# Two seams of a transformer block reordered, and the unit-matrix turns of TensorE left out

## The edit

Three things. The table of unit-matrix turns is emptied. The output projection, residual, statistics and norm of virtual batch `NV - 2` leave the last step of the heads for the list of the first seam, where they stand behind the rotation of the first window tile; the norm itself goes from GpSimd (`norm`) to VectorE (`norm_last`), and GpSimd keeps the store. In layer 1's MLP, the turn of layer 2's first batch (`window_first(1)`) goes behind the first up-projection of the last batch, into banks 6 and 7, and the first tile's query-key product and rotation (`window_fill(1)`) go ahead of the last batch's down-projection (`mpart`).

```diff
     (54, "wqk", (0, 0, 0)), (54, "wqk", (0, 0, 1)),
-    (54, "proj", (NV - 2, 0)), (54, "res", (NV - 2, 0)), (54, "stats", (NV - 2, 0)), (54, "rstd", (NV - 2, 0)), (54, "norm", (NV - 2, 0)),
-    (55, "proj", (NV - 2, 1)), (55, "res", (NV - 2, 1)), (55, "stats", (NV - 2, 1)), (55, "rstd", (NV - 2, 1)), (55, "norm", (NV - 2, 1)),
...
+LAST_PROJECTION = (
+    (-2.03, "proj", (NV - 2, 0)), (-2.03, "res", (NV - 2, 0)), (-2.03, "stats", (NV - 2, 0)),
+    (-2.02, "proj", (NV - 2, 1)), (-2.02, "res", (NV - 2, 1)), (-2.02, "stats", (NV - 2, 1)),
+    (-1.72, "rstd", (NV - 2, 0)), (-1.71, "rstd", (NV - 2, 1)), (-1.31, "norm_last", (NV - 2, 0)), (-1.30, "norm_last", (NV - 2, 1)),
+    (-0.90, "norm", (NV - 2, 0)), (-0.39, "norm", (NV - 2, 1)),
 )
...
-        seam += [(when, (kind, NV - 1) + part) for when, kind, part in LAST_BATCH] + [(3.0, ("load_mlp", 0))]
+        seam += [(when, (kind, NV - 1) + part) for when, kind, part in LAST_BATCH] + [(when, (kind,) + part) for when, kind, part in LAST_PROJECTION] + [(3.0, ("load_mlp", 0))]
...
         if n == NB:
-            out += [("mpart", L, NB - 1, i) for i in range(4)]
+            out += (window_fill(1) if L == 0 else []) + [("mpart", L, NB - 1, i) for i in range(4)]
...
-            if L == 0 and kind == "mtail" and b == NB - 1:
-                out += window_first(1) + window_fill(1)
+            if L == 0 and (kind, b) + part == ("mup", NB - 1, 0):
+                out += window_first(1)
...
 WARM = {
-    ("rope", 0, 0, 0): (7, 10),
-    ("val", 0, 0): (4, 18),
-    ("amax", 0, 1, 0): (6, 6),
-    ("wqk", 0, 1, 0): (2, 12),
-    ("wqkt", 0, 0, 0): (2, 13),
-    ("wqk", 0, 2, 0): (2, 6),
-    ("wqk", 1, 2, 0): (3, 13),
-    ("wqkt", 1, 1, 0): (3, 13),
-    ("wqk", 1, 3, 0): (3, 6),
 }
...
-                use(("wtr",) + a[:2] + (half,), (6 if a[1] else 0) + half)
+                use(("wtr",) + a[:2] + (half,), (6 if a[0] or a[1] else 0) + half)
...
             def norm_last(vb, half):
-                b, T = NB - 1, LNT[:, half]
-                dve.wait_ge(sem["rstd"], 2 * NV - 1 + half)
+                b, T = vb % NB, LNT[:, half]
+                dve.wait_ge(sem["rstd"], 2 * vb + 1 + half)
+                if vb < NV - 1:
+                    dve.wait_ge(sem["normed"], 2 * vb + half)
...
-                m.then_inc(sem["normed_last"], 1)
+                m.then_inc(sem["normed" if vb < NV - 1 else "normed_last"], 1)
...
             def norm(vb, half):
...
-                if vb < NV - 1:
+                if vb < NV - 2:
```

More of the change, by code:

```diff
@@ L90 @@
     (54, "wqk", (0, 0, 0)), (54, "wqk", (0, 0, 1)),
-    (54, "proj", (NV - 2, 0)), (54, "res", (NV - 2, 0)), (54, "stats", (NV - 2, 0)), (54, "rstd", (NV - 2, 0)), (54, "norm", (NV - 2, 0)),
-    (55, "proj", (NV - 2, 1)), (55, "res", (NV - 2, 1)), (55, "stats", (NV - 2, 1)), (55, "rstd", (NV - 2, 1)), (55, "norm", (NV - 2, 1)),
 ) + tuple((35 + k if k < 4 else 41 + k, "split_qkv", (0, k)) for k in range(10)) + (
     (53, "ot_out", (NV - 1, 2)), (53, "collect", (NV - 1, 0)),
+)
+LAST_PROJECTION = (
[3 more added lines that the diff above has]
+    (-0.90, "norm", (NV - 2, 0)), (-0.39, "norm", (NV - 2, 1)),
 )
@@ L126, in head_stages @@
     out += [("load_x", 2), ("load_bias",)]
-    last = {(kind,) + part for _, kind, part in LAST_STEP} | {(kind, NV - 1) + part for _, kind, part in LAST_BATCH} | set(LAST_HEADS)
+    last = {(kind,) + part for _, kind, part in LAST_STEP + LAST_PROJECTION} | {(kind, NV - 1) + part for _, kind, part in LAST_BATCH} | set(LAST_HEADS)
     places = {}
```

## The computation

```python
x = _layernorm(x + _L0_attn_ref(x, L0_attn_w_qkv, L0_attn_w_proj))
x = _layernorm(x + _L0_xattn_ref(x, ctx_1024, ctx_1024, Wq, bq, Wk, bk, Wv, bv, Wo, bo))
x = _layernorm(x + _L0_ffn_ref(x, wqkv, q_scale, k_scale, wo, ln_g, ln_b, w1, b1, w2, b2))

def _layer(x, wqkv, qs, ksc, wo, lg, lb, w1, b1, w2, b2):   # twice, inside _L0_ffn_ref
    q, k, v = jnp.split(shift_token(x) @ wqkv, 3, axis=-1)  # then split into heads
    q, k = rotary_xpos(l2norm(q) * qs, l2norm(k) * ksc)
    x = x + local_attention(q, k, v) @ wo
    h = shift_token(x)
    h = (h - mu) / jnp.sqrt(var + 1e-05) * lg + lb
    a, g = jnp.split(h @ w1 + b1, 2, axis=-1)
    return x + (a * gelu(g)) @ w2 + b2
```

## Where the time went without the edit

| what | value |
|---|---|
| median of 3 runs | 2047.09 us (2046.86 to 2048.8) |
| the profiled execution | 2047.91 us, span 2046.1 us, granted clock 0.981 |
| busy: TensorE, VectorE, ScalarE, GpSimd | 1953.4, 1650.6, 1525.4, 1249.7 us |
| turns of the unit matrix | 97, median 273 ns each (overlapped), first at 7.1 us, last at 1487.1 us |
| one tile's query-key product (`wqk`, L823) at 859.29 us | 3.43 us |
| the same at 887.22 us | 5.15 us |
| the same at 901.50 us | 3.40 us |

### Profiler output for the unedited kernel

The page is one execution under the profiler, slowest core; times in us unless marked ns, Lnnn a source line. Parts: engine busy times, 40 slices in busy tenths (PEclk is TensorE's granted clock), DMA queues, the critical chain, the costliest instruction groups (busy, mean ns, idle before and its releaser), DMA issues. The chain is left out here.

```text
span 2046.1 us, 55498 instructions
## 1 busy us (share of the span) xinstructions
PE 1953.4 (95%) x19773; PEld 1421.1 (69%) x19773; DVE 1650.6 (81%) x3927; ACT 1525.4 (75%) x3610; POOL 1249.7 (61%) x1184
## 2 busy tenths in 40 slices
PE   6999999999999999879999998999889999989997
PEld 5545555555555554458889887888678888888887
DVE  7888888988888889679999995664389999975775
ACT  2688888888888888738999887544289998884443
POOL 3445566544445443677888774554278877766775
PEclk9899999999999999989999999999899999999999
DMA  4233433333333334301000001100100000001211
GB/s 140 85 112 118 118 108 118 124 118 120 119 120 131 130 130 137 122 33 56 8 3 3 3 28 38 47 16 1 44 2 8 8 3 3 18 7 47 78 49 45
DMA packets 93639, 132.90 MB, mean 65 GB/s; under 512 B 13888, under 2 KB 45120, under 8 KB 93376
## 3 DMA queue, kind: packets, MB, share of 16 engines
q1 hardware_dynamic: 90816, 120.97, 18.3%
q0 software_dynamic: 2560, 8.39, 1.1%
HBM read 47.14 MB, written 29.89 MB: 38 GB/s over the span
## 5 line engine op out<-in xcount | busy, mean ns | idle before, releaser
L1248 DVE TENSOR_REDUCE MX<-PS 128x1 f32<-128x512 f32 x1024 | 641.3, 682 | 89.2 <-PE PS L718 85.7
L1059 ACT ACTIVATE PT<-PS 128x512 f32<-128x512 f32 x1024 | 553.6, 619 | 93.0 <-PE PS L731 90.1
L731 PE MATMUL PS<-QS,KS 64*128 64x512 f32 x1024 | 365.5, 436 | 3.3 <-ACT PT L1059 1.6
L718 PE MATMUL PS<-KS,QS 64*128 64x512 f32 x1024 | 353.0, 433 | 5.9 <-DMA KS<-HL 1.0
L731 PEld LDWEIGHTS PS<-QS,KS 64*128 64x128 f32 x1024 | 164.0, 185 | 245.4 <-issue 200.8
L747 PE MATMUL PS<-PT,VP 128*17 128x512 f32 x2048 | 269.5, 598 | 2.0 <-ACT OT L1066 1.2
L1629 POOL TENSOR_TENSOR PB<-PB,RC 128x512 f32<-128x512 f32 (+1 forms) x192 | 182.5, 959 | 135.9 <-DVE RC L1379 135.9
L1123 ACT ACTIVATE PB<-PB,NMf 128x256 f32<-128x256 f32 (+1 forms) x512 | 242.1, 491 | 0.0
L823 PE MATMUL PS<-WQ,XT 64*128 64x512 f32 x1536 | 218.0, 417 | 15.3 <-DVE RB L1333 8.9
L1369 DVE CUSTOM_DVE_ANT_0 PB<-PS,mk,RN 128x256 f32<-128x256 f32 (+1 forms) x512 | 203.8, 444 | 2.3 <-PE PS L894 1.9
L718 PEld LDWEIGHTS PS<-KS,QS 64*128 64x128 f32 x1024 | 168.2, 186 | 50.2 <-issue 38.8
(11 more groups left out here) (198 smaller groups left out, 4638.9 us busy)
## 6 DMA issues: line engine op xcount, KB each, us to landing
od<-OT SPq DMA_DIRECT2D x64, 256.0 KB, 2.7
QS<-HL SPq DMA_DIRECT2D x96, 128.0 KB
KS<-HL SPq DMA_DIRECT2D x96, 128.0 KB
QS<-HL SPq DMA_DIRECT2D x48, 256.0 KB
KS<-HL SPq DMA_DIRECT2D x48, 256.0 KB
OC<-od SPq DMA_DIRECT2D x32, 256.0 KB
OC<-rs SPq DMA_DIRECT2D x32, 256.0 KB
X<-x SPq DMA_DIRECT2D x8, 512.0 KB, 4.0
```

What stands on the lines that cost most here:

```text
L718: pe.matmul(PS[:, bank, :], QS[rows, s, h // 2, qt * P:(qt + 1) * P], KS[rows, s, h // 2, :], start=True, stop=True).then_inc(fills("amax" ...
L731: pe.matmul(PS[:, bank, :], KS[rows, s, pair, kt * P:(kt + 1) * P], QS[rows, s, pair, :], start=True, stop=True).then_inc(fills("score", v ...
L1059: act.activation(PT[:, kt % 2, 2 * i + half], PS[:, TURNS["score", vb, g, kt, half, i][0], :], ACT.Exp).then_inc(drains("score", vb, g, kt ...
L1248: dve.tensor_reduce(MX[:, vb % 2, h // 8, qt, c:c + 1], PS[:, TURNS["amax", vb, h, qt][0], :], AX, ALU.max).then_inc(drains("amax", vb, h, ...
```

## Expected

TensorE was taken to bound the kernel, busy for 1953.4 of 2046.1 us. Savings of 2.7 + 6.5 + 1 - 2 = 8.2 us gave a forecast of 2039 us, range 2033 to 2045.5.

## Timing with the edit

New time over old: 0.9965, so close to no change.

The changed kernel takes 2040.91 us in the median of 7 runs (2036.71 to 2041.68) against 2047.16 us before (7 runs, 2046.83 to 2048.8). The ratio is 0.9965, with a 95% interval of 0.9953 to 0.9976: 6.3 us less by the medians.

A forecast was written before the change was run, and what follows sets the result against it.

The forecast's parts named there:

- First seam: Last head into the first window tiles: moving batch NV-2's projection and putting its norm on VectorE saves 2.7 us.
- Second seam: Layer 1's MLP into layer 2's windows: early turn and product return 4.5 us idle, about 2 us slow product; sum 6.5.
- The unit-matrix turns: Mostly in waits: dropping the thirteen at 1473.35 us gains about 1 us; lost clock elsewhere is charged 2 us.
- The charge for the start: At the kernel's start and behind 1483 us, the dropped turns may have held the clock up: 2 us charged for both.

## Looking back

### Why the prediction was right, and where it was off

The main cause: the reordering of the second seam, from the MLP of layer 1 to the windows of layer 2, closed two waits of TensorE (2.1 and 3.4 us) and let the two products behind them run at the full clock. Alone, with all unit-matrix turns kept, it took the kernel from 2047.33 to 2038.46 us (ratio 0.9951, 0.9936 to 0.9966). The moved projection in the first seam adds a little (alone: ratio 0.9984, 0.9973 to 0.9994), and leaving the turns out takes part of it back. The prediction was 2039 us, the measured time is 2040.91 us. The way was right; that the number came so close is in part luck, as two terms of the sum were off against each other.

- **First seam, predicted 2.7 us.** The projection was to leave the path of the last head's products, and the norm was to free GpSimd. Both are seen: the reciprocal on VectorE came 1.5 us sooner and the turn of queries and keys 2.4 us sooner, released by VectorE's rotation instead of GpSimd. Alone, the move was worth 1.8 us by the medians, and the interval (1.2 to 5.5 us) holds the 2.7. In the profiled execution of the changed kernel a product at 900.43 us that was in part at the low clock (5.14 us instead of 3.40) gave some of it back. In the kernel with the same first seam, and turns in the second seam alone, that product took 3.38 us, so the order doesn't force it.
- **Second seam, predicted 6.5 us, too small.** I expected 4.5 us of idle time and 2 us of slow product. Between the traces both waits went completely, 2.1 us ahead of the first product and 3.4 us ahead of the second, and both products came up to the full clock (4.83 to 3.41 us and 5.91 to 3.44 us). That makes 5.5 + 3.9 = 9.4 us, and the reordering alone measured 8.9 us by the medians. The sum had left out the first product, which was slow as well (1.4 us), and it took 4.5 us of the idle time for no stated reason, where all of it went. It also said that the slow product made the next wait longer. This isn't so: that wait was 4.04 us behind the product of 5.91 us and 4.05 us behind the one of 3.44 us. The clock's part needs care: one execution with the old order and the old waits of this seam, of the kernel with the first seam alone reordered, also ran both products in 3.41 us, so the old order doesn't always bring the slow products. The turn of layer 2's first batch, moved alone, gave ratio 0.9984 (0.9975 to 0.9994); the rest comes from the product ahead of the down-projection, under which the first tile's rotation now runs.
- **The unit-matrix turns, predicted as 1 us of gain and 2 us of loss.** This is the term that was mis-sized most. I booked the thirteen turns of 3.04 us at 1473.35 us as a gain of 1 us, because they ended after the banks were free. That much was so: with them the product behind starts 0.9 us later. But its duration depends on them, and the sum took it as given. Without them TensorE idles 2.00 us between the turn of queries and keys and the third product, and the third and fourth products run at the low clock, in 5.80 and 5.94 us. With the 32 turns of that seam put back into the changed kernel they take 3.89 and 3.44 us, and the kernel took 2036.71 us instead of 2040.91: the turns left out cost 4.2 us by the medians, not a net 1 us. The times of single runs bear it out: with the 32 turns, or with all 97, the nine runs took 2033.67 to 2038.33 us, and six of the seven without them took 2038.65 us or more.
- **The charge for the start.** This wasn't borne out as a cost of the missing turns. At 808 us the changed kernel was 1.05 us behind the kernel before, but kernels that kept all their turns stood at +1.22, +1.28, +0.73 and -1.01 us, and the one that had only lost its turns at -0.29 us. That difference doesn't follow the turns. And putting back the turns of the second seam alone was as good as putting back all 97 (2036.71 and 2036.74 us).

In sum the measured effects are about -8.9 (second seam), -1.8 (first seam) and +4.2 us (turns), -6.5 us, against -6.3 us measured. The prediction had -6.5, -2.7 and +1.0. Each of the three is known only to within about 2 to 3 us, so the sum closes better than its terms are known.

The Trainium skill, "TensorE: Matmul & The Clock Gate", Part 1, says that the gate isn't in step with the start of a kernel, so that the number of matmuls at the low clock changes from run to run. The spread of the times agrees: the changed kernel's runs took 2036.71 to 2041.68 us, and those of the kernel with the first seam alone reordered 2039.53 to 2048.08 us; which products were slow in a run that wasn't profiled isn't shown. The same page of the Trainium skill calls the array's clock two-valued, 1.2 or 2.4 GHz. This case agrees: the same product takes 3.44 us at a granted clock of 1.00 and 5.94 us at 0.50, with times between where the clock changed during it (4.83 us at a mean of 0.65).

Open: why exactly the turns bring the clock back in the second seam and seem to do nothing in the first, where before the change the product behind twelve of them and a further wait ran in 5.03 us, and the one behind six of them in 5.15 us, all the same. The runs show that it is so, not which amount of work would be enough. Which of the three groups of turns in the second seam (13, 13 and 6) the fourth product needs wasn't tried either. Whether the old order without turns is slower at all (1.0008, 0.9999 to 1.0018) is open as well.

### What to carry to other kernels

When a pipeline drains and refills, look in the list of the stage before for work that is ready but stands behind something that isn't on the new pipeline's path, and issue the new pipeline's first product ahead of it, so that the first tile's vector work runs beneath it. A matmul that computes nothing and fills a wait may still be worth keeping: judge it by the duration of the products behind it, and put each group in or out by itself, since here the kernel with 32 of the 97 was as fast as the one with all. Where TensorE's clock falls in waits, compare several executions before you put down a few microseconds to an order of stages.

### What the hardware showed that I hadn't expected

The same product of 24 matmuls took 5.80 us behind an idle time of 2.00 us and 3.89 us behind thirteen turns that filled it. The turns didn't keep the clock up: in both traces it had already fallen in the 4.05 us wait ahead (0.50 over the turn of queries and keys). With the turns it was back up for most of that product, and at 1.00 for the next one; without them it was at 0.53 and 0.50. And with order and waits of a seam unchanged (2.1 and 3.38 us idle), two products took 4.83 and 5.91 us in one execution and 3.41 us each in another, of a kernel that differs only in an earlier seam, so that this seam was 4.6 us shorter with nothing changed in it.
